# A vision tower with two attentions and a routed expert layer: the entry table made on the chip, and the second attention's products on 32-row tiles

## The chip, the core and the metric

One of the eight cores of a Trainium2 chip runs the whole program. The metric is the device time of one execution in microseconds (us), from the runs of the kernel before: 296.52 us in the median of three (295.13 to 296.82). A core has TensorE (PE; its weight loads are listed as PEld), VectorE (DVE), ScalarE (ACT), GpSimd (POOL) and SyncE (SP), and 16 DMA engines that all queues share.

## The reference

32 images of 3 x 84 x 84 are cut into 25 patches of 16 x 16; each patch becomes a token of 192 numbers, a class token is put ahead (26 tokens an image, 832 in all). Two blocks follow, all in fp32.

```python
h = tokens(x) + positions                       # 32 x 26 x 192
h = h + attn1(layernorm(h))                     # 12 heads of 16, causal, within an image
z = layernorm(h)
y = z + attn2(rms(z) * w1)                      # 12 query heads of 64, 3 key/value heads, rotary, causal
m = rms(y) * w2
gates = top2(softmax(m @ w_router))             # 2 of 16 experts, their weights made to sum to 1
out = h + y + sum_e gate_e * ((silu(m @ Wg[e]) * (m @ Wu[e])) @ Wd[e])
```

## The kernel before

**Tokens.** A tile of 128 rows holds four images of 32 rows each, 26 of them real. Eight tiles make four groups (g = 0 to 3) of two tiles. Stage A of a group is embedding and first attention in phases a1 to a8, stage B the second attention and the router in phases b1 to b8. Each engine has its own program; the phases are functions of the same names in each of them. `stages` (L386) weaves three pairs of stages, as LEAD and FOLLOW list them: (A0, A1), (B0, A2), (B1, A3). Phases of a pair alternate, with the third pair of phases swapped. Groups 2 and 3 of stage B follow in an order written out by hand (TensorE's is b1(2), b1(3), b2(2), ranks(0), b2(3), b3(2), b3(3), b4(2), fillers, b5(2), b4(3), b6(2) first tile, b5(3), b6(2) second tile, b6(3), b7, b8 of both, ranks(1)). Fillers are matmuls whose result nobody reads (`keep_busy`, L1251, 96 columns each).

**Second attention.** b3 makes scores and softmax with queries of four heads stacked (104 rows are 4 x 26). b4 (PE L1409) turns the probabilities of each tile and key head: 104 x 128 becomes keys on the partitions (four images of 32 keys), 104 columns of head and query. ACT (L774, copies at L781) and DVE (L1054, copies at L1062) spread them, one copy for each image, into a block-diagonal tile of 416 columns, whose other blocks GpSimd has zeroed. b5 (PE L1425) multiplies all 128 key rows of a tile with it: four matmuls of 416 moving columns (L1432) and four of 208 (L1438), with 64 output rows each, two side by side. ACT (L788, L793) and DVE (L1068) copy the result; b6 (L1449) is the output projection. An fp32 matmul is two instructions in the trace, so a group's b5 shows 8 and 8. b7 turns the normalised tokens, b8 (L1463) is the router: small matmuls of 16 columns.

**Routing.** For each half q of the tokens (four tiles), DVE's `choose` (L1096) finds the two best experts and their one-hots, PE's `ranks` (L1474) counts with two matmuls (a strictly lower triangle and all ones), ACT copies the counts, and `place` (L1117) makes the slot of every token and choice: expert, place in the expert's list. GpSimd's `scatter` (L615) writes gate, row and destination to that slot in the table `slots` in DRAM, with eight indirect DMAs for each half (L623). The table was cleared early by SP. SP then reads back one entry tile (128 slots) for each of the 16 experts in four DMAs (L480), later those of the further tiles with 12 small ones (L487). DVE also works out the list of further tiles (`eid_ready`, last operation L1189), which ACT, DVE, GpSimd and SP read into registers.

**Steps.** A step is a tile of 128 slots of one expert: 16 fixed ones, one for each expert, then up to 12 further ones, of which four run here. GpSimd gathers the tokens (L646, `gather` L644), eight steps ahead, and scatters the scaled result to `parts` (L652). PE (L1556) runs gate and up (L1523 in 64-row tiles, L1529), turns the next step's tokens (L1511, L1512), and multiplies down for the step before (L1553). Weights of the last eight fixed steps are loaded late (`load_late`, L369): four pairs from ACT's queue after `tokens_out`, four from SP's, spaced by gathers. At the end SP and ACT read `parts` back, DVE adds the residual, and the output is stored.

## Time and profile before

| what | value |
|---|---|
| runs, median (lowest, highest) | 296.52 us (295.13, 296.82) |
| profiled execution: time, span | 296.05 us, 294.1 us |
| busy in the span | PE 248.3, PEld 219.2, DVE 139.4, ACT 99.0, POOL 114.9 us |
| share of the chain that ended last | PE 43%, POOL 18%, issue 17%, DVE 11%, ACT 6%, DMA 3% |
| mean granted TensorE clock | 0.933 of 2.4 GHz |
| DMA | 29.84 MB, 101 GB/s in the mean |

Busy time is the sum of an engine's instructions without overlaps. The span runs from the first to the last instruction; the time of the execution has 1.95 us around it. In the chain each piece is followed back to what released it, and "issue" is time in which an engine waited for nothing that the profile shows. A timeline row gives start, duration, engine, line, output and input with shapes, the count, and in brackets the idle time ahead with its releaser.

### The profile page before, as it was taken

To read this page: it belongs to the slowest core of one execution; us is meant where nothing else is said; L and a number is where in the kernel's file an instruction comes from. 1 tells how busy PE (TensorE), PEld (TensorE's weight loads), DVE (VectorE), ACT (ScalarE), POOL (GpSimd) and SP (SyncE) were. 2 spreads that over 40 slices of the span, in tenths; PEclk is the share of its full clock that TensorE was granted. 3 is DMA by queue.
4 is the path that set the end of the run, shared out by engine and by line. 5 is a ranking of instruction groups with operands and counts; after the bars stand their busy time and mean duration, and the time that the engine had idled before them with its cause. 6 is when DMAs were issued, how large, how long until landed. Compare 5 with 4: busy or idle time off the path is not lost.

```text
span 294.1 us, 5219 instructions
## 1 busy us (share of the span) xinstructions
PE 248.3 (84%) x1969; PEld 219.2 (75%) x1969; DVE 139.4 (47%) x379; ACT 99.0 (34%) x270; POOL 114.9 (39%) x126
## 2 busy tenths in 40 slices
PE   8988998999898897998999997603899999999910
PEld 8886887879687685887998687603799889997710
DVE  0266636687535687356578852640133222322204
ACT  0937933036521146415323621000333333334400
POOL 6043022580022791013670057373755555542220
PEclk9999999899999999999999997555999999999995
DMA  7504992023000050010000003392339811110026
GB/s 280 239 6 138 404 403 102 0 79 138 2 22 2 0 214 2 0 25 1 2 0 0 3 4 84 104 355 74 71 66 350 332 54 56 54 42 28 29 68 228
DMA packets 15665, 29.84 MB, mean 101 GB/s; under 512 B 6068, under 2 KB 10276, under 8 KB 15380
## 3 DMA queue, kind: packets, MB, share of 16 engines
q1 hardware_dynamic: 10948, 20.43, 19.8%
q10 hardware_dynamic: 2304, 5.16, 5.0%
q0 software_dynamic: 2384, 3.86, 4.4%
q8 instruction: 19, 0.31, 0.4%
q14 instruction: 10, 0.08, 0.1%
HBM read 25.36 MB, written 4.09 MB: 100 GB/s over the span
## 4 chain that ended last, share of the span: by engine, by line
PE 43%; POOL 18%; issue 17%; DVE 11%; ACT 6%; DMA 3%; POOLq 0%; DVEq 0%; ACTq 0%
PE bank L1386 8%; POOL parts L652 6%; POOL front L646 6%; PE bank L1449 6%; PE bank L1264 4%; PE bank L1403 3%; PE bank L1254 3%; PE bank L1469 2%; POOL slots L623 2%; ACT probs_by_key L781 2%; PE bank L1243 2%; POOL experts L598 2%; PE bank L1463 2%; PE bank L1286 2%; PE bank L1432 2%
## 5 line engine op out<-in xcount | busy, mean ns | idle before, releaser
L1254 PE MATMUL bank<-constants 128*128 128x96 f32 x182 | 26.1, 306 | 14.9 <-DMA slots<-slot_contents,slot_index 14.9
L1254 PEld LDWEIGHTS bank<-constants 128*128 128x128 f32 x182 | 25.0, 220 | 15.2 <-DMA slots<-slot_contents,slot_index 15.0
L652 POOL DMA_INDIRECT parts<-front,probs_by_key x19 | 18.7, 983 | 33.7 <-DVE front L1210 33.7
L1386 PE MATMUL bank<-experts,front 96*96 96x208 f32 x160 | 30.5, 350 | 0.6 <-DVE experts L1033 0.6
L1200 DVE TENSOR_TENSOR probs_by_key<-bank,probs_by_key 128x128 f32<-128x128 f32 x48 | 11.2, 285 | 41.5 <-ACT probs_by_key L871 22.3
L1386 PEld LDWEIGHTS bank<-experts,front 96*96 96x96 f32 x160 | 27.1, 170 | 3.4 <-DVE experts L1033 1.0
L598 POOL TENSOR_TENSOR experts<-experts 96x416 f32<-96x416 f32 x20 | 22.4, 1128 | 12.3 <-DVE experts L1033 12.3
L1033 DVE TENSOR_TENSOR experts<-bank,constants 96x416 f32<-96x416 f32 x40 | 21.4, 581 | 10.9 <-PE bank L1386 5.6
L623 POOL DMA_INDIRECT slots<-slot_contents,slot_index x16 | 15.9, 994 | 25.2 <-DVE slot_index L1141 21.2
L1529 PE MATMUL bank<-probs_by_key,experts 128*128 128x128 f32 x192 | 25.7, 284 | 0.0
L1529 PEld LDWEIGHTS bank<-probs_by_key,experts 128*128 128x128 f32 x192 | 22.6, 191 | 1.9
L646 POOL DMA_INDIRECT front<-moe_in,probs_by_key x20 | 19.2, 962 | 10.1 <-issue 5.8
L1553 PE MATMUL bank<-experts,probs_by_key 128*128 128x192 f32 (+1 forms) x114 | 21.8, 327 | 0.7 <-ACT probs_by_key L879 0.7
L871 ACT ACTIVATE probs_by_key<-bank 128x128 f32<-128x128 f32 x48 | 11.6, 277 | 28.0 <-PE bank L1529 28.0
L540 POOL TENSOR_TENSOR rstd_a<-variance_a,constants 128x2 f32<-128x2 f32 (+1 forms) x8 | 6.9, 860 | 35.8 <-DVE variance_a L919 19.3
L860 ACT ACTIVATE probs_by_key<-bank 128x256 f32<-128x256 f32 x20 | 7.7, 384 | 33.3 <-PE bank L1512 33.3
L1553 PEld LDWEIGHTS bank<-experts,probs_by_key 128*128 128x128 f32 x114 | 18.1, 190 | 0.9 <-issue 0.9
L1210 DVE TENSOR_SCALAR front<-bank,probs_by_key 128x192 f32<-128x192 f32 x19 | 7.9, 417 | 17.1 <-PE bank L1553 17.1
L983 DVE TENSOR_TENSOR experts<-experts,constants 96x1248 f32<-96x1248 f32 x8 | 14.6, 1862 | 2.9 <-ACT experts L717 2.9
L1523 PE MATMUL bank<-probs_by_key,experts 64*128 64x128 f32 x192 | 15.0, 289 | 1.1 <-ACT probs_by_key L860 1.1
L540 POOL TENSOR_TENSOR rstd_b<-variance_b,constants 128x2 f32<-128x2 f32 x4 | 2.9, 715 | 33.1 <-DVE variance_b L1077 33.1
L1523 PEld LDWEIGHTS bank<-probs_by_key,experts 64*128 64x128 f32 x192 | 12.0, 187 | 4.7 <-issue 4.0
(191 smaller groups left out, 473.3 us busy)
## 6 DMA issues: line engine op xcount, KB each, us to landing
experts<-wgu SPq DMA_DIRECT2D x6, 768.0 KB, 6.3
patches<-xp SPq DMA_DIRECT2D x6, 384.0 KB, 5.3
experts<-wdn SPq DMA_DIRECT2D x1, 2304.0 KB, 13.3
experts<-wgu ACTq DMA_DIRECT2D x4, 576.0 KB, 7.7
experts<-wgu SPq DMA_DIRECT2D x4, 576.0 KB, 7.3
front<-fw SPq DMA_DIRECT2D x1, 1840.0 KB, 7.6
experts<-wdn ACTq DMA_DIRECT2D x4, 288.0 KB, 5.7
experts<-wdn SPq DMA_DIRECT2D x4, 288.0 KB, 5.7
```

The costliest lines, as they stand in the source:

```text
L598: pool.tensor_tensor(to, w.tmp[:, n % 2, :, 0], w.tmp[:, n % 2, :, 1], ALU.add).then_inc(rope_add, 1)
L623: pool.indirect_dma_start(slots, bass.IndirectOffsetOnAxis(sidx[:, k, t:t + 1], 0), pay[:, k, t, :], None).then_inc(scattered, 16)
L646: pool.indirect_dma_start(xy[:, j * D:j * D + D], None, moe_in, bass.IndirectOffsetOnAxis(entry[:, j * 3 + 1:j * 3 + 2].bitcast(I32), 0)). ...
L652: pool.indirect_dma_start(parts, bass.IndirectOffsetOnAxis(entry[:, j * 3 + 2:j * 3 + 3].bitcast(I32), 0), xy[:, j * D:j * D + D], None).t ...
L983: last = dve.tensor_tensor(w.kbd[:, c], w.k1[:, c].unsqueeze(2).to_broadcast([C, GI, HC, S]), const("head_of_row", C).unsqueeze(1).unsquee ...
L1033: last = dve.tensor_tensor(w.tmp[:, n % 2, m], eo, turn[:, m].unsqueeze(2).to_broadcast([C, 2, GI, S]), ALU.mult)
L1254: mm(bank[:, 0:96], eye, eye[:, 0:96], start=True, stop=True)
L1386: last = mm(w.ps[(2, 3, 0)[n % 3]][0:C, CT * e:CT * e + CT], wqk2[:, k, (n + 4) % 5, e, :], real(w.fTb, k), start=(k == 0), stop=(k == 1))
L1449: last = mm(w.ps[(3, 0)[t]][:, 0:D], w.ot2a[:, k, t, :] if k < R else w.ot2b[:, k - R, t, :], wout[:, k, :], start=(k == 0), stop=(k == 5))
L1523: mm(banks[half][c][:, 0:128], big[rows, a + 2 * FF + 128 * c:a + 2 * FF + 128 * c + 128], xT[rows, 128 * half:128 * half + 128], start=Tr ...
L1529: mm(banks[half][c][:, 0:128], big[:, b:b + 128], xT[:, 128 - 128 * half:256 - 128 * half], start=False, stop=True)\
L1553: last = mm(ps[5][:, 0:D], hT[j % 2][:, 128 * k:128 * k + 128], w, start=(k == 0), stop=(k == NF - 1))
```

## The change

**Second attention.** ACT and DVE copy the turned probabilities in one operation each, without spreading them (`pT2`); the block-diagonal tile and its zeroing are gone. b5 makes one matmul for each tile, key head and image, of 32 key rows, 64 output rows and 104 columns (16 of them), or 52 columns (16 more). Each image writes its own PSUM bank. ACT then copies two banks, DVE two, 624 columns each, once all are done.

**Table.** `scatter`, the DRAM table, its clearing and the read-back are gone. The ranks are accumulated over tiles by matmuls (5 for the first half, 6 for the second, in place of 2) and read from PSUM in the second half. DVE makes from each slot a one-hot of 128 columns (`spot`), GpSimd multiplies the expert one-hots by row numbers and by gates (`payload_rows`, `payload_gates`), and PE multiplies both: the result, folded by one more matmul, holds row, destination and gate of each slot on its partition. The same is done for the further tiles inside steps 6 and 7, with DVE's part spread over steps 1 to 7. All eight late weight pairs are issued by SP, each behind a gather. New fillers: 3 ahead of b8(2) and b8(3), 5 and 6 around ranks(1), and 10 in place of 16 ahead of the first step.

```diff
 def b4(g):                                     # ACT
-    for i in range(IPT):
-        rows = slice(32 * i, 32 * i + 32)
-        last = act.activation(w.pbd[rows, 0:2, :, i, :].rearrange("p g t n -> p (g t) n"),
-                              w.ps[2][rows, 0:4 * 104].rearrange("p (a n) -> p a n", a=4), ACT.Copy)
-    last.then_inc(pbd_a, 1)
+    act.activation(w.pT2[:, 0:2 * GT * R * S], w.ps[2][:, 0:2 * GT * R * S], ACT.Copy).then_inc(pbd_a, 1)
 def b4(g):                                     # DVE
-    for i in range(IPT):
-        rows = slice(32 * i, 32 * i + 32)
-        last = dve.tensor_copy(w.pbd[rows, 2, :, i, :], w.ps[3][rows, 0:2 * 104].rearrange("p (a n) -> p a n", a=2))
+    dve.tensor_copy(w.pT2[:, 2 * GT * R * S:], w.ps[3][:, 0:GT * R * S]).then_inc(pbd_d, 1)
 def b5(g):                                     # PE
     for t in range(GT):
         for n in range(2):
-            last = mm(w.ps[t][64 * n:64 * n + 64, 0:IPT * R * S], w.v2[:, t, 64 * n:64 * n + 64],
-                      w.pbd[:, n, t].rearrange("p i n -> p (i n)"), start=True, stop=True,
-                      tile_position=(0, 64 * n))
-        last.then_inc(pv2_done, 1)
+            for i in range(IPT):
+                rows = slice(32 * i, 32 * i + 32)
+                mm(attended[64 * n:64 * n + 64, i, t, 0:R], w.v2[rows, t, 64 * n:64 * n + 64],
+                   probs[rows, n, t], start=True, stop=True, tile_position=(32 * i, 64 * n))
...
 def b5(g):                                     # ACT; DVE the same with 2:4
-    act.wait_ge(pv2_done, g * 3 + 1)
...
+    act.wait_ge(pv2_done, g + 1)
+    act.activation(w.ot2_by_image[:, 0:2], w.by_image[:, 0:2], ACT.Copy).then_inc(ot2_a, 1)
 def ranks(q):                                  # PE
-    if q:
-        keep_busy(ps[5], 8)
     pe.wait_ge(ohs_ready, q + 1)
...
+    mm(ps[5][:, RANKS:], const("before"), ohs[:, q].rearrange("p t e -> p (t e)"), start=True, stop=False)
+    for t in range(RT):
+        last = mm(ps[5][:, RANKS + (t + 1) * E:], const("ones"),
+                  ohs[:, q, t].unsqueeze(1).to_broadcast([128, RT - t, E]),
+                  start=False, stop=(q == 0 and t == RT - 1))
+    if q:
+        last = mm(ps[5][:, RANKS:], const("ones"),
+                  first_sum[:, :].unsqueeze(1).to_broadcast([128, RT + 1, E]), start=False, stop=True)
+def table(n, q):                               # PE, n = 0 rows, 1 gates
+    pe.wait_ge(pay_set, q + 1)
+    for k in range(TOPK):
+        pe.wait_ge(spot_ready, q * TOPK + k + 1)
+        for t in range(RT):
+            last = mm(ps[n][32 * t:32 * t + 32, 0:128],
+                      pay[:, q, k * RT + t].rearrange("p v e -> p (v e)"), spot[:, q, k, t],
+                      start=(q == 0 and k == 0), stop=(q == 1 and k == TOPK - 1), tile_position=(0, 32 * t))
+def fold(n):
+    pe.wait_ge(table_ready, n + 1)
+    mm(ps[3 + n][:, 0:2 * E], tables[n], const("fold"), start=True, stop=True).then_inc(fold_done, 1)
 # PE, after b7(2)
+keep_busy(ps[7], 3)
 b8(2)
 b7(3)
+keep_busy(ps[7], 3)
 b8(3)
+table(0, 0)
+keep_busy(ps[7], 5)
 ranks(1)
-pe.wait_ge(scattered, 16 * TOPK * TILES)
-keep_busy(ps[7], 16)
+keep_busy(ps[7], 6)
+table(0, 1)
+table(1, 0)
+fold(0)
+table(1, 1)
+fold(1)
+keep_busy(ps[7], 10)
+pe.wait_ge(rows_in, 2)
+pe.wait_ge(gates_in, 1)
 x_turn(0)
 # DVE, place(q): after the slot
+for k in range(TOPK):
+    dve.tensor_tensor(spot[:, q, k], ramp.unsqueeze(1).to_broadcast([128, RT, 128]),
+                      slot[:, q, k * RT:k * RT + RT].unsqueeze(2).to_broadcast([128, RT, 128]),
+                      ALU.is_equal).then_inc(spot_ready, 1)
 # DVE, after place(1)
+dve.wait_ge(fold_done, 1)
+dve.tensor_scalar(ent_rows[:, 0, 0:E], ps[3][:, 0:E], float(TOKENS), None, ALU.add).then_inc(rows_in, 1)
...
 # SP
-for n in range(LATE // 2, LATE):
-    j = FIRST + 2 * (n - LATE // 2) - 1
+for n in range(LATE):
+    j = max(0, FIRST + 2 * (n - LATE // 2) - 1)
     sp.wait_ge(gathered[j % GATHERS], (j // GATHERS + 1) * 16)
     load_late(sp, n)
 # ACT
+copy_table(0)
+copy_table(1)
-for n in range(LATE // 2):
-    load_late(act, n)
 act.wait_ge(eid_ready, 1)
 # PE, step(j)
+if j == OVER + 1: pe.wait_ge(over_ready, 1)
+if j == OVER + 2: pe.wait_ge(over_read, 1)
...
 x_turn(min(j + 1, STEPS - 1))
+if j == OVER: over_table()                     # OVER = 6; 16 matmuls of 128 columns, 32-column tiles
+if j == OVER + 1: over_fold()
```

## Rows read from the trace of the kernel before

**Rows 1.** The page: its head line.

```profile
span 294.1 us, 5219 instructions
```

**Rows 2.** The chain that ended last, in order of time: start, us, what.

```profile
191.51 0.97 POOL slots L623
...
200.49 2.77 DMA slots<-slot_contents,slot_index
203.28 1.64 DMA probs_by_key<-slots
```

**Rows 3.** The timeline of the routing, from the router's matmuls to the first step.

```profile
177.38 1.06 PE L1463 MATMUL bank<-front,experts 96*128 96x16 f32 x8 [0.98 <-ACT experts L808]
182.21 1.89 PE L1463 MATMUL bank<-front,experts 96*128 96x16 f32 x8 [0.68 <-ACT experts L808]
...
186.42 0.22 DVE L1115 TENSOR_TENSOR one_hot_sum<-one_hot 128x64 f32<-128x64 f32 x1
...
190.54 0.17 DVE L1141 TENSOR_TENSOR slot_index<-slot,constants 128x8 int32<-128x8 f32 x1
...
191.49 0.48 DVE L1171 TENSOR_TENSOR patches<-expert_tiles,constants 128x256 f32<-128x256 f32 x1
...
194.72 0.38 DVE L1189 CAST lists<-lists_f 1x37 int32<-1x37 f32 x1
...
209.74 0.94 PE L1523 MATMUL bank<-probs_by_key,experts 64*128 64x128 f32 x12 [0.62 <-ACT probs_by_key L860]
```

**Rows 4.** Windows: stretch, length, each engine's busy time (instructions), granted clock, DMA.

```profile
184.00:188.00 4.00, 4.00 (x20) 4.00 (x20) 2.76 (x20) 0.21 (x1) 2.24 (x3) 0.50 0.32 80
203.00:207.00 4.00, 3.69 (x17) 3.70 (x18) 0.00 (x0) 0.00 (x0) 0.99 (x1) 0.50 0.28 6
222.00:240.00 18.00, 18.00 (x163) 16.27 (x162) 5.51 (x20) 5.54 (x21) 9.80 (x10) 1.00 0.72 270
```

**Rows 5.** The timeline of the steps: the first expert matmuls of two neighbouring ones.

```profile
216.50 0.94 PE L1523 MATMUL bank<-probs_by_key,experts 64*128 64x128 f32 x12
...
220.10 0.94 PE L1523 MATMUL bank<-probs_by_key,experts 64*128 64x128 f32 x12
```

**Rows 6.** The timeline of group 0's second attention beside group 2's first.

```profile
72.67 2.07 ACT L781 ACTIVATE probs_by_key<-bank 32x416 f32<-32x416 f32 x4 [0.76 <-PE bank L1420]
72.68 1.31 PE L1312 MATMUL bank<-experts 128*32 128x156 f32 x32
...
74.79 1.62 PE L1432 MATMUL bank<-probs_by_key,experts 128*64 128x416 f32 x8 [0.80 <-ACT probs_by_key L781]
...
76.03 0.73 ACT L734 ACTIVATE experts<-experts 128x624 f32<-128x624 f32 x1 [1.29 <-DVE experts L941]
76.24 0.87 PE L1438 MATMUL bank<-probs_by_key,experts 128*64 128x208 f32 x8
...
77.83 4.17 PE L1449 MATMUL bank<-front,attended 128*128 128x192 f32 x24
```

**Rows 7.** The timeline: values' products of the first attention, group 2.

```profile
81.92 1.51 PE L1343 MATMUL bank<-experts 128*32 128x64 f32 x48
```

**Rows 8.** The timeline of the second attention of groups 2 and 3.

```profile
159.72 1.94 PE L1254 MATMUL bank<-constants 128*128 128x96 f32 x16
...
160.55 1.51 DVE L1062 COPY probs_by_key<-bank 32x208 f32<-32x208 f32 x4
...
162.21 1.62 PE L1432 MATMUL bank<-probs_by_key,experts 128*64 128x416 f32 x8 [0.55 <-DVE probs_by_key L1062]
...
165.47 2.19 PE L1449 MATMUL bank<-front,attended 128*128 128x192 f32 x12
```

**Rows 9.** The timeline around the first half's ranks.

```profile
143.07 0.33 PE L1482 MATMUL bank<-one_hot_sum,constants 128*128 128x64 f32 x2
...
143.47 1.52 PE L1374 MATMUL bank<-front,experts 96*128 96x192 f32 x8
```

**Rows 10.** DMA issues by line: queue, kind, count, median us to landing.

```profile
front<-moe_in,probs_by_key POOLq DMA_INDIRECT x20, 2.7
```

More of the change, by code:

```diff
@@ L56 @@
 _n = 0
-for _name, _w in (("pos", D), ("who", 128), ("eye", 128), ("neghalf", 2 * GT), ("number", TILES), ("spare", TABLE_TILES),
+for _name, _w in (("pos", D), ("who", 128), ("eye", 128), ("neghalf", 2 * GT),
                   ("mask1", S), ("head_of_row", HC),
                   ("group_of_row", G), ("turn", 4 * S), ("before", 128), ("ones", 128),
-                  ("unrouted", 1), ("trash", TOPK * TILES), ("expert_slots", E), ("steps", MOST), ("less", E * E),
-                  ("iota", E), ("tile_iota", LISTED)):
+                  ("unrouted", 1), ("steps", MOST), ("less", E * E),
+                  ("ramp", 128), ("fold", 2 * E), ("rows", 2 * KT * 2), ("apart", STEPS)):
     _C[_name] = (_n, _w)
@@ L116, in build_tower @@
         rc = [sb("rowrecip_a", [128, NR]), sb("rowrecip_b", [128, NR])]
-        ps = [ctx.enter_context(nc.psum_tensor(f"bank{i}", [128, 512], F32)) for i in range(8)]
+        banks = ctx.enter_context(nc.psum_tensor("banks", [128, 8, 512], F32))
+        ps = [banks[:, i, :] for i in range(8)]
         def const(name, rows=128):
@@ L247, in build_tower @@
         hT = [under(FF) for _ in range(2)]
-        entry = under(STEPS * 3)
+        tables = [under(128) for _ in range(2)]
+        pay_at = at[0] - 2 * 128 - 4 * FF
+        pay_rows, pay_gates = [
+            by_key[:, pay_at + 2 * KT * 2 * E * n:pay_at + 2 * KT * 2 * E * (n + 1)]
+            .rearrange("p (q a v e) -> p q a v e", q=2, a=KT, v=2) for n in range(2)]
+        assert 2 * 2 * KT * 2 * E <= 4 * FF
+        spot_at = _F["wqk2"][0]
+        assert spot_at >= E * D and 2 * KT * 128 <= 5 * 2 * C * 2 + 2 * D
+        spot = front[:, spot_at:spot_at + 2 * KT * 128].rearrange("p (q k t r) -> p q k t r", q=2, k=TOPK, t=RT)
         at = [0]
@@ L1126, in place @@
                 if q == 0:
-                    then(dve.tensor_copy(cum[:, 0, :], const("expert_slots")))
-                dve.wait_ge(ranks_read, q + 1)
-                for i in range(RT):
-                    then(dve.tensor_tensor(cum[:, RT * q + i + 1, :], ranks[:, (RT + i) * E:(RT + i + 1) * E],
-                                           cum[:, RT * q + i, :], ALU.add))
-                then(dve.tensor_tensor(rank[:, :], ranks[:, 0:RT * E],
-                                       cum[:, tiles, :].rearrange("p t e -> p (t e)"), ALU.add))
@@ L1480, in ranks @@
                     pe.wait_ge(v2_ready, 3)
-                flat = ohs[:, :, :].rearrange("p t e -> p (t e)")
-                mm(ps[5][:, RANKS:RANKS + RT * E], const("before"), flat, start=True, stop=True)
-                mm(ps[5][:, RANKS + RT * E:RANKS + 2 * RT * E], const("ones"), flat,
-                   start=True, stop=True).then_inc(ranks_done, 1)
+                pe.wait_ge(sum_set, 1)
+                mm(ps[5][:, RANKS:], const("before"), ohs[:, q].rearrange("p t e -> p (t e)"), start=True, stop=False)
@@ new lines, in fold, with over_table @@
+            def fold(n):
+                pe.wait_ge(table_ready, n + 1)
+                mm(ps[3 + n][:, 0:2 * E], tables[n], const("fold"), start=True, stop=True).then_inc(fold_done, 1)
+            def over_table():
+                pe.wait_ge(sg_ready, OVER * NF + 1)
+                pe.wait_ge(over_pay, 2)
+                pe.wait_ge(over_spot, 2)
+                for q in range(2):
+                    for k in range(TOPK):
+                        for t in range(RT):
+                            last = mm(ps[0][32 * t:32 * t + 32, 128:256],
+                                      pay_over[:, q * KT + k * RT + t].rearrange("p v e -> p (v e)"), spot[:, q, k, t],
+                                      start=(q == 0 and k == 0), stop=(q == 1 and k == TOPK - 1),
+                                      tile_position=(0, 32 * t))
+                last.then_inc(over_done, 1)
@@ L1486, in _, with over_fold @@
+            def over_fold():
+                pe.wait_ge(sg_ready, (OVER + 1) * NF + 1)
+                mm(ps[0][:, 128:128 + 2 * E], tables[0], const("fold"), start=True, stop=True).then_inc(over_folded, 1)
             stages([a1, a2, a3, a4, a5, a6, a7, a8], [b1, b2, b3, b4, b5, b6, b7, b8])
```

346 lines of the change are left out of this document (192 added, 154 removed).

## The prediction

> **What bounds it now.** I read the page first: the profiled execution spans 294.1 us [rows 1] and took 296.05 us, 1.95 more than its span and 0.47 under the median of the runs shown, 296.52. Then the chain of waits in order of time, to see which engine carries each stretch. Up to 184 us it is TensorE, step by step through two attentions. Then comes a stretch that computes almost nothing: eight scatters leave GpSimd one behind the other from 191.51, the last lands at 203.26, the table is read back until 204.9, and only then can tokens be gathered [rows 2]. The timeline gives this stretch its length. The last router matmul ends at 182.21 + 1.89 = 184.10 and the first expert matmul starts at 209.74 [rows 3]: 25.6 us. Third, windows for the clock: TensorE has half its clock (1.2 GHz) in 184 to 188 although it is busy in all of them, and in 203 to 207; after that it has 2.4 GHz [rows 4]. From 209.74 on the steps follow each other every 3.60 us [rows 5] with no gap in TensorE, and GpSimd, which issues two indirect transfers of about 1 us in each, keeps up. So the steps are bound by TensorE; what is saved ahead of them arrives at the end undiminished.
>
> **Part 1, the turned probabilities and values' products, stages paired with a first attention (groups 0 and 1).** Before, ACT needs 2.07 us for four copies, while TensorE runs 1.31 us of the other group's scores (to 73.99) and then stands until 74.79 [rows 6]. One copy of the same 416 columns costs one of the four, 0.52, and is over at 73.2, so the products start at 73.99: 0.8 earlier. They were 16 instructions, from 74.79 to 77.11 (2.32 us) [rows 6]; they become 64 (32 matmuls, two passes each). No row has tiles small in both directions. The nearest has 32-column tiles and 64 moving columns: 48 in 1.51 us, 31 ns each [rows 7]; the scores' 32 in 1.31 are 41 ns each [rows 6]. I take 31, as most of the new ones are that thin: 2.0 us; at 41 it would be 2.6. Then the outputs: 624 columns on ACT and as many on VectorE, at most 1.5 times the 0.52 of 416, about 0.8, which now all lie behind the last product. They hide beside the first attention's transposes, which wait for the exp at 76.03 [rows 6]; that exp itself comes about 0.6 earlier, since VectorE has one copy in place of four ahead of its row maxima. So copies and transposes are both over at about 77.0, where the output projection started at 77.83. That is 0.8 us, and group 1 has the same pattern: **-1.6**.
>
> **Part 2, groups 2 and 3, which have no partner.** The products of group 2 waited at 162.21 for VectorE's four copies (1.51 us from 160.55), behind eight filler matmuls over at 161.66 [rows 8]. One copy is over at 160.9, so the fillers are now the last: 0.55 saved. ACT is free for group 3's exp sooner, and the products take 2.0 for 2.3, so by the same walk the projection of group 2's first tile starts at 164.6 instead of 165.47 [rows 8]; group 3's products give 0.3 more: **-1.15**. The memsets taken from GpSimd lay beside all this and give nothing; its new payload products (four of 256 columns, about 1 us each) are done before TensorE asks for them. In ranks(0), four instructions took 143.07 to 143.47 [rows 9]; now there are ten, on an engine without gaps: **+0.6**.
>
> **Part 3, from group 3's projection to the router's end.** Three fillers now stand in each of the two waits for ACT's copy. The router took 1.06 us at full clock for group 2 and 1.89 for group 3 [rows 3]: the clock had fallen in between, after waits of about 1 us. With the waits filled it probably stays up until the router's end; that gives 0.8 on the router and 0.4 on the transposes: **-1.2**. If it falls all the same, the six instructions of filler last longer than the wait they stand in: +0.6.
>
> **Part 4, the table.** I count from the router's end. Choosing ends with the one-hot sum at 186.64, 2.54 later [rows 3], as before. The ranks are 12 instructions of about 0.1 [rows 9] and a tail of 0.3: 4.2 (one by one at the router's full-clock pace of 0.13 [rows 3]: 4.3). VectorE's two small operations of 128 columns: VectorE gives 0.22 for 64 and 0.48 for 256 [rows 3], so 0.31 each: 4.9. The two one-hots of 512 columns, on the same line 0.83 each: 6.5. The last eight matmuls and a tail 0.6, ACT's copy 0.4, the fold behind 16 instructions of the gates' table 1.0, VectorE's conversion 0.3: about 8.8. GpSimd starts 0.80 after VectorE's index is ready (190.71 to 191.51) [rows 2, 3]: 9.6. A gather lands in 2.7 [rows 10]: 12.3, and 1.0 later, after the transposes and their copy, the first expert matmul starts: 13.3. Beside it runs the list of the extra tiles, which ACT awaits before its first copy: 16 small VectorE operations took 4.4 us (190.71 to 195.10) [rows 3]; 13 of them stand behind the conversion, 3.6, to 12.4. It is level with the gather and costs nothing, or up to 1. All this at full clock. At half clock fillers cost about 0.22 [rows 4] for 0.12 [rows 8] and the small matmuls twice as much. Then the ranks start at 3.6 behind table(0, 0) and its fillers, the second fillers end at 9.2, the fold is done at 12.3, and the ten last fillers hold the first transposes until 18.8: 20. The stretch is sparse (waits of 0.9 us, matmuls of few columns), as the one was after which the clock had fallen, so I take a fall in its middle, with the last fillers bringing it back: 1.3 more than the full-clock walk, 14.6. Against 25.6 that is **-11.0** (bounds -5.6 and -12.3).
>
> A rule of the Trainium skill speaks against this part and part 1: TensorEngine Tiling (Array Packing), Key Properties, has a change of the tiling mode drain the engine. If each of about ten new changes of mode between here and the first step cost a matmul's latency of 0.2 to 0.3 us, part 4 would be 2 to 3 us smaller, and the total 286. The rows do not show such a toll clearly: each step of 3.60 us changes mode twice with TensorE busy throughout [rows 5].
>
> **Part 5, the steps.** The table of the extra tiles adds 32 instructions to step 6, at 34 to 41 ns [rows 6, 7], and a fold to step 7: **+1.3**. VectorE gets about 7 us of new work spread over steps 1 to 7; it is busy 5.5 of 18 us there [rows 4], so a piece of 2 us fits into a step but for some tenths. The four late weight loads that left ACT's queue for SP's, and the four already there, now start when the first gather has landed. ACT's queue had nothing behind them; SP's has lost the table's clearing and 16 small reads ahead of them. The transfers of steps 222 to 240 ran at 270 GB/s [rows 4] without slowing a step; 8 x 864 KB at that rate are 26 us, the first is due after eight steps, 28.8 us. Nothing.
>
> **Sum:** -1.6 - 1.15 + 0.6 - 1.2 - 11.0 + 1.3 = -13.05 us. From 296.05 that is 283.0, from the median 283.5.
>
> **Rivals.** (a) *The clock stays low* from 180 us to the first steps. For: in 184 to 188 full business did not bring it back [rows 4]. Against: the fillers from 203 to 207 did, and the stretch now has no idle gap of 15 us. Then part 3 is +0.6, part 4 -5.6, the sum -5.85 and the total 290.7. (b) *Slower:* tiles of 32 rows and 64 columns do not overlap. Every matmul instruction would then take its whole duration, some 0.3 us; 64 of them are 19 us in place of 2.3, four times: +67, so 350. It decides from 31 + 13/(4 x 64) x 1000 = 82 ns an instruction on, where the whole gain is eaten. For: no row has such tiles. Against: column tiles reach 31 ns [rows 7], and the four images write four different banks. (c) *The late weights are late:* under 240 GB/s the loads outlast the eight steps, and step 8 waits; with gathers and scatters on the same engines some 3 us, 286.5. Against: the first half is needed one step at a time.
>
> **Chances.** The forecast's case 0.77, (a) 0.12, (b) 0.05, (c) 0.06. In the forecast's case the ends are -14.4 (parts 3 and 4 at their best, clock never down) and about -9 (clock down for most of part 4, products at 41 ns, list on the path): 282 to 287.5. The range reaches to (a), 291, and 2 us below the best, since the prices of the thin tiles and of the one-hots come from their nearest rows: 280 to 291. A measurement of this kernel can tell about 0.5% (1.5 us) from no change. Only (b) ends slower; faster by more than that 0.93, same 0.02, slower 0.05.
>
> **What would show it.** The products: 64 instructions in about 2.0 us and starting right behind the other group's scores. Projections of groups 0 and 1 each 0.8 earlier. The stretch from router's end to first expert matmul near 14.6, no scatter in it, and the granted clock in it saying which walk holds. Steps still at 3.60, step 6 longer by 1.1, no wait at step 8. Wrong it would be if the products take over 3 us, if ACT's first copy waits long for the list, or if the first expert matmul comes later than 18 us behind the router.

## The result and the profile after

The changed kernel took **279.28 us** in the median of five runs (278.78 to 283.30), the kernel before 296.82 on the same chip (295.13 to 297.21). The ratio is 0.943, 95% interval 0.937 to 0.948: 17.5 us less. Runs more than 1.5% above the fastest of the same kernel (here the one of 283.30) stand in the medians and ranges of this document, but not in the ratios. The profiled execution took 281.31 us with a span of 279.5, so it is one of the longer ones. A later run of the same kernel (after_again, below) gave a profile of 277.4 us; both stand in the table, since they differ in one place that matters.

| stretch, us | before | forecast of the difference | after | difference | after_again | difference |
|---|---|---|---|---|---|---|
| group 0: first transpose of probabilities to output projection | 5.83 | -0.8 | 4.87 | -0.96 | 4.88 | -0.95 |
| group 1: the same | 5.82 | -0.8 | 4.85 | -0.97 | 4.86 | -0.96 |
| ranks of the first half | 0.40 | +0.6 | 1.04 | +0.64 | 1.04 | +0.64 |
| groups 2 and 3: first transpose to router of group 2 | 18.25 | -1.15 | 17.92 | -0.33 | 16.22 | -2.03 |
| router of group 2 to router's end | 6.72 | -1.2 | 5.09 | -1.63 | 5.11 | -1.61 |
| router's end to first expert matmul | 25.64 | -11.0 | 12.40 | -13.24 | 12.41 | -13.23 |
| first expert matmul to the end | 84.36 | +1.3 | 86.10 | +1.74 | 85.94 | +1.58 |
| all the rest | 147.1 | 0 | 147.2 | +0.15 | 146.9 | -0.1 |
| span | 294.1 | -13.05 | 279.5 | -14.6 | 277.4 | -16.7 |

The timeline of group 0 in the kernel after, TensorE and one instruction of ACT (start, duration, line, operation, shapes, count, idle time ahead), answers to [rows 6]:

```profile
72.33 0.76 PE L1453 MATMUL banks<-constants,probs 104*128 104x104 f32 x6 [0.26 <-DVE probs L1029]
73.01 1.30 PE L1345 MATMUL banks<-experts 128*32 128x156 f32 x32
74.24 0.61 PE L1469 MATMUL banks<-probs_by_key,experts 32*64 32x104 f32 x32
74.65 0.60 PE L1475 MATMUL banks<-probs_by_key,experts 32*64 32x52 f32 x32
...
75.69 0.73 ACT L717 ACTIVATE experts<-experts 128x624 f32<-128x624 f32 x1 [2.17 <-DVE experts L923]
...
76.52 0.85 PE L1364 MATMUL banks<-constants,experts 128*128 128x128 f32 x6 [1.26 <-issue]
77.20 1.63 PE L1486 MATMUL banks<-front,attended 128*128 128x192 f32 x9
```

The 64 small instructions start right behind the other group's scores and are over at 75.25: 1.01 us, where 2.0 were forecast. The first of the second line starts 0.41 after the first of the first, so 32 instructions take 13 ns each. Only a part of this arrives: TensorE then stands 1.26 us. Its transposes start 0.10 behind the end of the first attention's exp on ACT (75.69 + 0.73), which the forecast had named as what they wait for.

The timeline from the router's end (179.94 + 1.06 = 181.00) to the first step answers to [rows 3]:

```profile
179.94 1.06 PE L1500 MATMUL banks<-front,experts 96*128 96x16 f32 x8
...
183.09 0.23 DVE L1095 TENSOR_TENSOR one_hot_sum<-one_hot 128x64 f32<-128x64 f32 x1
...
184.98 0.29 DVE L1115 TENSOR_TENSOR picked<-one_hot,banks 128x128 f32<-128x128 f32 x1 [0.94 <-PE banks L1523]
185.30 0.29 DVE L1117 TENSOR_REDUCE slot<-picked 128x8 f32<-128x128 f32 x1
185.62 1.29 DVE L1120 TENSOR_TENSOR front<-constants,slot 128x512 f32<-128x512 f32 x2
...
187.46 0.28 ACT L792 ACTIVATE probs_by_key<-banks 128x128 f32<-128x128 f32 x1 [5.34 <-PE banks L1534]
187.79 0.41 PE L1542 MATMUL banks<-constants,probs_by_key 128*128 128x32 f32 x2
...
188.60 0.17 DVE L1153 SCALAR_TENSOR_TENSOR entry_rows<-banks,empty_rows_apart 128x16 int32<-128x16 f32 x1
...
189.40 1.18 POOL L628 DMA_INDIRECT front<-moe_in,entry_rows  x1 [4.66 <-DVE entry_rows L1153]
...
191.86 0.17 DVE L1171 CAST lists<-lists_f 1x25 int32<-1x25 f32 x1
...
192.36 0.30 PE L1597 MATMUL banks<-constants,front 128*128 128x128 f32 x1 [0.50 <-DMA front<-moe_in,entry_rows]
...
193.40 0.94 PE L1609 MATMUL banks<-probs_by_key,experts 64*128 64x128 f32 x12 [0.63 <-ACT probs_by_key L838]
```

No scatter is left. The chain runs through choosing, ranks, one-hots, products, ACT's copy, fold and VectorE's index to GpSimd, whose gather ends the last wait. The list of further tiles (191.86 + 0.17) is ready before the gather lands: it costs nothing.

Windows of the kernel after (stretch, length, busy us of PE, PEld, DVE, ACT and POOL with instructions, granted clock, DMA share, GB/s) answer to [rows 4]:

```profile
162.00:164.00 2.00, 1.12 (x7) 0.96 (x8) 1.87 (x4) 0.70 (x2) 0.43 (x1) 0.91 0.00 0
164.00:166.00 2.00, 2.00 (x8) 2.00 (x8) 1.86 (x7) 0.01 (x1) 0.62 (x1) 0.50 0.00 0
...
180.00:184.00 4.00, 3.49 (x40) 3.10 (x40) 2.71 (x20) 0.20 (x1) 0.60 (x1) 1.00 0.64 160
184.00:188.00 4.00, 3.75 (x55) 3.12 (x54) 2.25 (x7) 0.28 (x1) 0.64 (x2) 1.00 0.53 172
188.00:192.00 4.00, 3.47 (x40) 3.00 (x39) 3.12 (x14) 0.28 (x1) 2.14 (x2) 1.00 0.10 25
```

The clock is full through the whole stretch in which the forecast had it fall, and half at 164 to 166, in groups 2 and 3, where the forecast had not. Group 2's projection there took 3.87 us for 12 instructions; in after_again it did not fall, and that is the 1.7 us between the two profiles' fourth rows.

In the steps, one place answers to [rows 5]: the step that makes the table of the further tiles.

```profile
214.56 0.94 PE L1609 MATMUL banks<-probs_by_key,experts 64*128 64x128 f32 x12
...
217.18 1.08 PE L1552 MATMUL banks<-front,patches 128*32 128x128 f32 x32
...
219.37 0.94 PE L1609 MATMUL banks<-probs_by_key,experts 64*128 64x128 f32 x12
```

It is 4.81 us long for 3.60, the next one 3.82. The first step is 3.16, as before, the others 3.60. The late weights arrive between 195 and 215 us at 366 GB/s with TensorE busy 19.53 of 20 us.

### The profile page after: what moved, and what is told of

Read it like the earlier page. It is cut to its first block, busy times and chain, and to the rows that moved or that the text cites. A ratio compares the mean times of both kernels' runs of the same rounds, so it can differ in the third digit from the quotient of the medians.

```text
span 279.5 us, 5713 instructions
## 1 busy us (share of the span) xinstructions
PE 245.4 (88%) x2283; PEld 219.5 (79%) x2283; DVE 141.0 (50%) x376; ACT 91.9 (33%) x253; POOL 98.6 (35%) x102
## 4 chain that ended last, share of the span: by engine, by line
PE 51%; DVE 16%; POOL 14%; issue 11%; ACT 4%; DMA 3%; POOLq 0%; DVEq 0%; ACTq 0%
PE banks L1486 6%; PE banks L1419 5%; PE banks L1615 5%; PE banks L1297 4%; POOL experts L573 4%; POOL parts L634 4%; PE banks L1436 3%; PE banks L1639 3%; PE banks L1609 3%; PE banks L1506 3%; POOL rstd_a L528 2%; DVE experts L908 2%; POOL front L628 2%; PE banks L1345 2%; POOL experts L578 2%
## 5 line engine op out<-in xcount | busy, mean ns | idle before, releaser
L634 POOL DMA_INDIRECT parts<-front,entry_rows x19 | 20.2, 1064 | 31.4 <-DVE front L1235 31.1
L1419 PE MATMUL banks<-experts,front 96*96 96x208 f32 x160 | 29.3, 339 | 1.3 <-DVE experts L1015 1.3
L1419 PEld LDWEIGHTS banks<-experts,front 96*96 96x96 f32 x160 | 25.9, 163 | 4.0 <-DVE experts L1015 2.0
L573 POOL TENSOR_TENSOR experts<-experts 96x416 f32<-96x416 f32 x20 | 23.6, 1187 | 13.3 <-DVE experts L1015 13.3
L1015 DVE TENSOR_TENSOR experts<-banks,constants 96x416 f32<-96x416 f32 x40 | 21.4, 581 | 11.3 <-PE banks L1419 5.9
L1615 PE MATMUL banks<-probs_by_key,experts 128*128 128x128 f32 x192 | 25.7, 284 | 0.0
L1615 PEld LDWEIGHTS banks<-probs_by_key,experts 128*128 128x128 f32 x192 | 22.6, 191 | 1.9
L628 POOL DMA_INDIRECT front<-moe_in,entry_rows x20 | 19.5, 975 | 12.4 <-issue 5.2
L1287 PE MATMUL banks<-constants 128*128 128x96 f32 x188 | 23.4, 276 | 0.0
L1639 PE MATMUL banks<-experts,probs_by_key 128*128 128x192 f32 (+1 forms) x114 | 22.0, 329 | 0.7 <-ACT probs_by_key L857 0.7
L1287 PEld LDWEIGHTS banks<-constants 128*128 128x128 f32 x188 | 22.1, 192 | 0.4 <-issue 0.2
L1486 PEld LDWEIGHTS banks<-front,attended 128*128 128x128 f32 x72 | 13.3, 212 | 0.3 <-issue 0.2
```

The source lines that it names most:

```text
L573: pool.tensor_tensor(to, w.tmp[:, n % 2, :, 0], w.tmp[:, n % 2, :, 1], ALU.add).then_inc(rope_add, 1)
L628: pool.indirect_dma_start(xy[:, j * D:j * D + D], None, moe_in, bass.IndirectOffsetOnAxis(ent_rows[:, 0, j:j + 1], 0)).then_inc(gathered[j ...
L634: pool.indirect_dma_start(parts, bass.IndirectOffsetOnAxis(ent_rows[:, 1, j:j + 1], 0), xy[:, j * D:j * D + D], None).then_inc(y_out, 16)
L1015: last = dve.tensor_tensor(w.tmp[:, n % 2, m], eo, turn[:, m].unsqueeze(2).to_broadcast([C, 2, GI, S]), ALU.mult)
L1287: mm(bank[:, 0:96], eye, eye[:, 0:96], start=True, stop=True)
L1419: last = mm(w.ps[(2, 3, 0)[n % 3]][0:C, CT * e:CT * e + CT], wqk2[:, k, (n + 4) % 5, e, :], real(w.fTb, k), start=(k == 0), stop=(k == 1))
```

## Experiments

The times are medians. The kernel before, on the same chip beside them, took 294.91 us for attn_only, table_only, fill_gap and pay_late, 295.95 for after_again, best and the two without fillers, and 295.62 for the other four; each ratio is against it.

### The two halves of the change apart

`attn_only` is the kernel before with the second attention of the kernel after and no more; `table_only` is the kernel after with the second attention of the kernel before.

```diff
 # attn_only, against before: b4 and b5 on ACT, DVE and PE; pbd and its memsets gone
-    last.then_inc(pbd_a, 1)                    # four copies
+    act.activation(w.pT2[:, 0:2 * GT * R * S], w.ps[2][:, 0:2 * GT * R * S], ACT.Copy).then_inc(pbd_a, 1)
...
 # table_only, against after: the same lines the other way round
```

> The kernel before with only the second attention changed; table, scatters and read-back as before. Theory: the four groups save 0.97 + 0.97 and about 2 us where the clock holds (0.3 where it falls in groups 2 and 3), so 293 to 295 us against 296.5; the 64 product instructions take about 1.0 us a group. Rival (the attention part is what carried the unforeseen 4 us): 290 us or less.

> The changed kernel with the second attention as before (spread copies, block-diagonal tile, 16 product instructions). Theory: the table brings 13.2 us between the router and the first expert matmul, 1.6 ahead of it through the new fillers, and costs 0.6 in the first ranks and 1.5 to 1.7 in the steps: 12.5 us, so about 284 us. Rival (the table's stretch is only so short because the attention ends earlier or leaves the clock up): the stretch is over 14.6 us and the time over 286.

attn_only: 290.64 us, ratio 0.988 (0.982 to 0.994), 4.3 us less than before. Its profile has groups 0 and 1 at 4.87 and 4.86, groups 2 and 3 at 15.81 with the clock full from 158 to 178, so **-2.4** against the 18.25 of before, and the routing at 24.51, all scatters in it. table_only: 284.89 us, ratio 0.965 (0.960 to 0.970), 10.0 less. Groups 0 to 3 stand at 5.82, 5.83 and 18.25 as before, the ranks at 1.03, router to router's end at 5.11, the routing at 12.39. The two ratios multiplied give 0.953, the whole change on the chip of after_again 0.950 (0.944 to 0.956): the halves add up within what can be told. The routing is as short without the new attention as with it, and groups 2 and 3 are at least as short without the new table. The expectations for the times, 293 to 295 and about 284, were missed by 2.4 and met within 1 us.

The stretches of the two profiles do not simply add up. The router's 1.6 us less stand in both, since the clock stayed full there in both, and attn_only has another 1.1 in the routing for the same reason. And both spans (289.1 and 283.2) are about 2 us longer than their stretches let expect: behind TensorE's last instruction they take 14.6 and 14.4 us, where the kernel before took 12.6 and the kernel after 12.9, with the read-back of `parts` at 5.7 and 5.4 us for 3.4 and 3.7. Neither edit touches this code, and no run shows the reason; over all profiles this end takes 12.6 to 14.6 us.

The timeline of attn_only, TensorE alone, shows what the second attention of groups 2 and 3 is worth when nothing disturbs it:

```profile
157.34 0.76 PE L1388 MATMUL banks<-constants,probs 104*128 104x104 f32 x6 [0.35 <-DVE probs L1019]
...
159.81 0.61 PE L1404 MATMUL banks<-probs_by_key,experts 32*64 32x104 f32 x32
...
161.74 0.76 PE L1388 MATMUL banks<-constants,experts 104*128 104x104 f32 x6 [0.92 <-DVE experts L1019]
162.55 2.19 PE L1421 MATMUL banks<-front,attended 128*128 128x192 f32 x12
...
165.61 2.22 PE L1421 MATMUL banks<-front,attended 128*128 128x192 f32 x12
```

In the kernel before, group 2's first transpose is at 159.13, its projection at 165.47 [rows 8], and the projection of group 3 follows here:

```profile
169.84 2.22 PE L1449 MATMUL bank<-front,attended 128*128 128x192 f32 x12
```

Group 2's projection starts 5.21 behind the first transpose in place of 6.34, 1.13 less, and group 3's 3.06 behind group 2's in place of 4.37, 1.31 less.

### What disturbs groups 2 and 3: the idle gap, and GpSimd beside VectorE

In the kernel after TensorE stands 1.35 us ahead of group 3's transposes (161.47 to 162.82), and the clock falls behind that gap in the profiled execution. Two experiments follow, each a small edit. `fill_gap` fills the gap with ten fillers. `pay_late` moves GpSimd's payload products of the first half behind its stage of group 2.

```diff
 # fill_gap, PE b4(g)
-    keep_busy(w.ps[3], (0, 14, 4, 0)[g])
+    keep_busy(w.ps[3], (0, 14, 4, 10)[g])
 # pay_late, POOL
+b6(2)
 payload_rows(0)
...
-b6(2)
```

> The changed kernel with ten fillers on TensorE between the products of group 2 and the turned probabilities of group 3, where it stood idle for 1.35 us and had half its clock from about 163.8 to 167.1. Theory (the fall is due to that idleness): full clock there in every execution, the profiled execution 1.7 us shorter than the changed kernel's 281.3 profiled one and the spread between executions smaller, median about 278.9. Rival (the fall has nothing to do with that gap): same as the changed kernel, 279.3, the half clock still there in some executions.

> The changed kernel with GpSimd's payload products of the first half moved behind its work for group 2. Theory (GpSimd's product at 161.5 held up VectorE's weighing of group 3, 1.30 in place of 0.88 us, over a port that both share): that weighing is back at 0.88, group 3's transposes start 0.4 us earlier, 278.9 us. Rival (VectorE's 1.30 has another cause): it stays at 1.30 and the time is the same.

fill_gap: 280.39 us (279.80 to 280.75), ratio 0.950 (0.946 to 0.955). The clock is full in every window from 158 to 168, and the mean clock of all six runs is 0.980 to 0.984; but group 3's transposes start at 163.61, 5.72 behind group 2's (4.83 in the kernel after): the fillers last longer than the wait. Groups 2 and 3 take 16.80 us, between the 17.92 of the kernel after and the 16.22 of after_again. The median is 1.5 above the expected 278.9. pay_late: 279.90 us (278.87 to 281.31), ratio 0.949 (0.945 to 0.954), 1.0 above its expectation. The kernel after was not run beside these two on their chip, and by the ratios neither can be told from it (0.943, and 0.950 in after_again), so what follows is read from the rows. Here are the two kernels side by side, first the kernel after, then pay_late:

```profile
161.46 1.30 DVE L1029 TENSOR_TENSOR experts<-experts,rowrecip_a 104x312 f32<-104x312 f32 x2
...
161.55 0.88 POOL L601 TENSOR_TENSOR probs_by_key<-one_hot,constants 128x256 f32<-128x256 f32 x1 [8.40 <-PE banks L1475]
...
162.82 0.75 PE L1453 MATMUL banks<-constants,experts 104*128 104x104 f32 x6 [1.35 <-DVE experts L1029]
...
163.63 3.87 PE L1486 MATMUL banks<-front,attended 128*128 128x192 f32 x12
```

```profile
161.32 0.88 DVE L1029 TENSOR_TENSOR experts<-experts,rowrecip_a 104x312 f32<-104x312 f32 x2
...
162.26 0.76 PE L1453 MATMUL banks<-constants,experts 104*128 104x104 f32 x6 [0.93 <-DVE experts L1029]
...
163.07 2.19 PE L1486 MATMUL banks<-front,attended 128*128 128x192 f32 x12
```

The same two VectorE operations take 1.30 us while GpSimd's runs and 0.88 without it; GpSimd's takes 0.88 beside them and 0.62 alone (at 183.40). The 0.42 lies wholly on the path: transposes 4.41 behind group 2's for 4.83. The Trainium skill, SBUF — State Buffer, "SBUF: two separate sides", has VectorE and GpSimd share a pair of ports as an exclusive lock when VectorE's operation has two inputs in SBUF and GpSimd's reads SBUF; this trace agrees in that each holds up the other, though together they take 1.30, less than the 1.50 of one behind the other (0.88 + 0.62).

> The changed kernel with the first half's payload products behind GpSimd's work for group 2, and four fillers in the gap that is then 0.95 us long. Theory: no half clock in groups 2 and 3, group 3's weighing at 0.88 us: 277 to 278.5 us and a small spread. Rival (the two gains overlap, or the fillers delay the transposes): same as the changed kernel.

`best` takes pay_late with four fillers in the gap in place of ten (`(0, 14, 4, 4)`): 279.60 us (279.05 to 279.94), ratio 0.947 (0.942 to 0.952). After_again, on the same chip, is at 280.22 (279.03 to 281.44). The medians differ by 0.6 us, 0.2%, which is not told apart, and the expected 277 to 278.5 is missed. The spread is 0.9 us in place of 2.4, over six runs each. That the fillers did this is not shown: the mean clocks of the runs overlap (0.977 to 0.984, and 0.975 to 0.985), and the end behind TensorE's last instruction alone varies by 2 us between profiles.

### The kernel after once more, and the fillers taken out

> The changed kernel, unaltered, as the measure for the other three on the same chip: 279.3 to 280. The stretch from the last router matmul to the first expert matmul 12.4 us and steps of 3.60 with 4.81 and 3.82 for steps 6 and 7, whatever the clock does in groups 2 and 3.

After_again: 280.22 us, ratio 0.950 (0.944 to 0.956), 0.2 above what was expected. Its clock is full from 158 to 172, with a gap of the same 1.35 us in front. So have four other profiles (act_loads, no_fill3, no_fill_route, over_twice), and the clock stays full there in all of them. So the fall in groups 2 and 3 is a matter of the execution, not of the kernel: one profile of six with this gap shows it. That the gap is its cause is not shown, nor that fillers in the gap prevent it, since the other five have no fall without them either.

```diff
 # no_fill3, PE, ahead of b8(2) and of b8(3)
-keep_busy(ps[7], 3)
 # no_fill_route, PE
-keep_busy(ps[7], 5)                             # ahead of ranks(1)
-keep_busy(ps[7], 6)                             # behind it
-keep_busy(ps[7], 10)                            # ahead of the first gather's wait
```

> The changed kernel without the three fillers ahead of each of the two last routers. Theory of the prediction (the fillers hold the clock until the router's end): the clock falls at about 179 us in most executions as it did in the kernel before, and the time is 1.5 to 2.5 us longer. Rival (whether it falls there depends on the moment, not on these fillers; the attention change alone also reached the router's end at full clock): same within 0.5 us.

> The changed kernel without the fillers of the table's stretch (5 and 6 around the second ranks, 10 ahead of the first step). Theory (they keep the clock up through the stretch): the clock falls in it, the stretch grows from 12.4 to 14 us or more and the first one or two steps run at half clock, 2 to 4 us more in all. Rival (the table's own matmuls are enough): 12.4 us and the same time.

no_fill3: 283.88 us (280.57 to 286.43), ratio 0.956 (0.947 to 0.964), 3.7 more than after_again where 1.5 to 2.5 were expected, though the intervals of the two ratios overlap, so the times alone do not decide. In its profile the clock is 0.51 at 176 to 180, router to router's end takes 6.77 for 5.11, and the routing 15.45 for 12.41. Two of its executions, at a mean clock of 0.977 and 0.979, took 281.6 and 280.6, so it doesn't fall each time. The three fillers (six instructions) ahead of each router do not make it faster; with them it met the full clock in all eleven profiles that have them, and without them in one of three (attn_only, but not no_fill3 and the kernel before). attn_only, which lacks them, took 5.10, as its clock stayed up.

no_fill_route: 284.99 us (282.32 to 287.02), ratio 0.963 (0.956 to 0.970), 4.8 more. Every one of its runs has a mean clock of 0.954 or less. Its windows:

```profile
180.00:184.00 4.00, 2.21 (x25) 1.95 (x17) 2.67 (x20) 0.20 (x1) 1.24 (x2) 0.65 0.51 129
184.00:188.00 4.00, 2.48 (x32) 1.91 (x36) 2.21 (x6) 0.15 (x1) 0.00 (x0) 0.50 0.53 160
188.00:192.00 4.00, 2.85 (x32) 1.78 (x24) 1.63 (x8) 0.40 (x2) 1.31 (x2) 0.50 0.00 0
192.00:196.00 4.00, 1.76 (x12) 1.42 (x14) 1.35 (x7) 1.61 (x2) 3.09 (x4) 0.50 0.59 151
```

The routing takes 15.02 us (+2.6) and the first step 4.71 in place of 3.16 (+1.55). Expected were 14 us or more for the stretch and 2 to 4 in all. So the forecast's fall of the clock exists without the fillers, and the fillers, of which it knew, prevent it.

### The price of the thin tiles

Three kernels for the durations themselves.

```diff
 # same_tile, PE b5: the loop over images outermost, so that neighbours use the same 32 rows
-for t in range(GT):
+for i in range(IPT):
     for n in range(2):
-        for i in range(IPT):
+        for t in range(GT):
             mm(...)
...
 # products_twice, PE b5: all products made twice
+for _ in range(2):
 # over_twice, PE over_table: the table of the further tiles made twice
-for q in range(2):
+for q in (0, 1, 0, 1):
```

> The changed kernel with its products ordered by image first, so that eight matmuls (16 instructions) in a row go to the same 32 rows, in place of rows that change with every matmul. Theory (the 13 ns an instruction comes from row tiles working at the same time, each with its own instructions waiting): order matters, since 16 instructions in a row on one row tile cannot all overlap; the 64 instructions take 1.5 to 2.5 us in place of 1.0. Rival (instructions are taken far enough ahead for any order, or each is simply short): 1.0 us again.

> The changed kernel with each group's 64 product instructions issued twice, the second time over the first with the same result. Theory (beside a first attention the products have 1.2 us of slack up to the exp that the transposes wait for, alone in groups 2 and 3 they have it only for group 2): groups 0 and 1 start their projection 0.1 to 0.3 us later, group 3's products cost 1.0: +1.2 to +1.8 us in all. Rival (the products are on the path everywhere): +4 us.

> The changed kernel with the 16 matmuls of the further tiles' table in step 6 made twice. Theory (they stand in TensorE's way in full, at 34 ns an instruction): step 6 takes 4.81 + 1.0 = 5.8 us, no other step changes. Rival (of the 1.21 us that step 6 is longer a good part is waiting, on the gates' first part or the one-hots): 5.3 us or less, or step 7 grows as well.

The timeline of same_tile, TensorE, group 0 (the first and the last products, with such pieces all between them):

```profile
74.36 0.58 PE L1469 MATMUL banks<-probs_by_key,experts 32*64 32x104 f32 x8
...
76.05 0.44 PE L1473 MATMUL banks<-probs_by_key,experts 32*64 32x52 f32 x8
76.63 0.84 PE L1364 MATMUL banks<-constants,experts 128*128 128x128 f32 x6
77.48 1.38 PE L1484 MATMUL banks<-front,attended 128*128 128x192 f32 x7
```

The same 64 instructions take 2.13 us, 33 ns each, for 1.01. The kernel's one execution took 282.55 us; no verdict rests on that, since the products' own rows carry it. Of the 1.1 us only 0.17 reach the projection in groups 0 and 1 (5.04 and 5.04 for 4.87 and 4.85): the wait for the exp takes the rest. The Trainium skill, TensorEngine Tiling (Array Packing), Key Properties, has different tiles execute in parallel; the trace agrees, with 13 ns when neighbours lie on different rows and 33 when they lie on the same.

products_twice, the same stretch:

```profile
74.21 0.61 PE L1470 MATMUL banks<-probs_by_key,experts 32*64 32x104 f32 x32
74.62 0.55 PE L1476 MATMUL banks<-probs_by_key,experts 32*64 32x52 f32 x27
...
75.38 0.58 PE L1476 MATMUL banks<-probs_by_key,experts 32*64 32x52 f32 x30
76.48 0.85 PE L1364 MATMUL banks<-constants,experts 128*128 128x128 f32 x6 [0.52 <-issue]
77.16 1.63 PE L1487 MATMUL banks<-front,attended 128*128 128x192 f32 x9
```

64 more instructions cost 0.74 us (75.96 for 75.22), 12 ns each, and nothing of it arrives in group 0: the projection is 4.87 behind the first transpose either way. In group 1 it is 5.22 for 4.85. In groups 2 and 3 the stretch is 16.54 for the 16.22 of after_again: group 3's projection starts 3.79 behind group 2's for 3.06, and 0.42 comes back, since GpSimd's payload product now starts behind VectorE's two operations, which take 0.88. That makes some 0.7 us in all, where 1.2 to 1.8 were expected. The kernel took 280.18 us (279.89 to 281.99), ratio 0.950 (0.944 to 0.956): doubling the products cannot be told from the kernel after. over_twice has its step at 5.67 us for 4.81, so 32 instructions of 128 columns cost 0.86, 27 ns each; its one execution took 281.36 us.

From the two doublings comes a bound on what it costs to change into a block of tiles and out of it. The first 32 table instructions cost step 6 1.21 us, the second 0.86: 0.35 more. The first 64 products took 1.01, the second 0.74: 0.27 more, a good part of it the usual end of a last matmul. The Trainium skill, TensorEngine Tiling (Array Packing), Key Properties, has a change of mode drain the engine: such a remainder leaves room for that, and no run here separates it. At the 2 to 3 us that the prediction worked out for it the routing would have been longer than the full-clock walk, and it is 0.9 shorter.

### The late weights back on ACT's queue

```diff
 # SP
-for n in range(LATE):
+for n in range(LATE // 2, LATE):
 # ACT, behind both table copies
...
+act.wait_ge(tokens_out[0], 2 * 16 * IPT)
+act.wait_ge(tokens_out[1], 2 * 16 * IPT)
+for n in range(LATE // 2):
+    load_late(act, n)
```

> The changed kernel with the first four late weight pairs issued by ScalarE behind its two table copies, as the kernel before did, in place of SyncE behind the first gathers. Theory (the loads' place costs nothing in the changed kernel, since the first is due at step 8, and moved ahead they only collide with the first gather): the first gather lands later, the stretch from the last router matmul to the first expert matmul is 12.6 to 14 us, the time the same or 1 us more. Rival (the move to SyncE was what delays something): steps 1 to 8 or the end come earlier, 279 us or less.

act_loads: 284.85 us (282.62 to 286.00), ratio 0.963 (0.956 to 0.970), 4.6 more than after_again's 280.22 on another chip and 4.7 more than products_twice on the same; at most 1 more was expected. Its timeline and windows:

```profile
186.89 0.33 ACTq L388 DMA_DIRECT2D experts<-wdn  x1
...
187.30 1.18 POOL L628 DMA_INDIRECT front<-moe_in,entry_rows  x1 [4.64 <-DVE entry_rows L1159]
...
192.84 0.44 PE L1603 MATMUL banks<-constants,front 128*128 128x128 f32 x1 [3.06 <-DMA front<-moe_in,entry_rows]
...
194.13 1.65 PE L1615 MATMUL banks<-probs_by_key,experts 64*128 64x128 f32 x12 [0.62 <-ACT probs_by_key L844]
```

```profile
190.00:192.00 2.00, 0.00 (x0) 0.00 (x0) 0.00 (x0) 0.00 (x0) 1.66 (x2) 1.00 1.07 379
192.00:194.00 2.00, 0.66 (x2) 0.29 (x2) 0.00 (x0) 0.39 (x2) 1.18 (x2) 0.63 0.93 359
194.00:196.00 2.00, 1.87 (x13) 1.68 (x14) 0.00 (x0) 1.28 (x1) 0.60 (x1) 0.50 1.02 282
```

The first load goes out 0.4 us ahead of the first gather. From the gather's issue to the first transpose it is 5.54 us in place of 2.96; TensorE stands 3.06 us, all 16 DMA engines are full, the clock falls behind the stand, and the first step takes 5.40 in place of 3.16. The routing is 15.20. So 2.6 of the 5.0 us that routing and first step are longer is the transfers' own price; the first step's 2.2 go with the half clock.

## Why the prediction was right and where it was wrong

The direction and the mechanism were right: most of the gain is the wait for the scatters, which is gone. The time was 4.2 us too high and the measured median lies 0.7 us below the range. The step that failed is in part 4, the fall of the clock; beside it some sizes were wrong.

**Part 1** (-1.6, measured -1.93 on both groups). The products' price was wrong by a factor of two, 31 ns an instruction where 13 were measured, because the nearest row had 32-column tiles on the same 128 rows, and the new ones lie on four different sets of rows. The step that followed held it in bounds: the exp of the first attention is what the transposes wait for, as the prediction said, and same_tile and products_twice show that 1.1 us more or 0.7 more in the products moves group 0 by 0.17 and by nothing.

**Part 2** (-1.15, measured -2.4 undisturbed, -2.0 in after_again, -0.3 in the profiled execution). These groups have no partner, so here the error of the 31 ns arrives, but in group 3 alone. There attn_only has 1.31 less where 0.3 was forecast. In group 2 it has 1.13 where 0.87 was forecast: TensorE then stands 0.92 us and waits for VectorE, which takes the rest. Two things went against the part that the prediction had costed at nothing. GpSimd's payload product was said to be done before TensorE asks for it, which is true, but it makes VectorE's operations beside it 0.42 longer. And the clock fell behind the gap ahead of group 3's transposes in the profiled execution, 1.7 us; it did not in the five other profiles that have the gap of 1.35 us. The ranks, +0.6, came out at +0.64.

**Part 3** (-1.2, measured -1.63). Right in kind: the clock stays full up to the router's end, and without the fillers it falls in some executions.

**Part 4** is the step that failed, in its last choice: "so I take a fall in its middle, with the last fillers bringing it back: 1.3 more than the full-clock walk, 14.6". It measured 12.40, with no fall in any window, and 12.37 to 12.43 in the eight other profiles of kernels that keep the table, the fillers and the order of the loads. The reason given, that the stretch is sparse, did not look at what stands in it: with 10, 12 and 20 instructions of fillers TensorE is busy 3.5 to 3.8 of every 4 us there. no_fill_route, without them and busy 1.8 to 2.9, has the fall and costs 15.02. The walk itself was 0.9 too long. Against the walk's marks, counted from the router's end: one-hot sum 2.3 (2.54), slots 4.6 (4.9), one-hots 5.9 (6.5, since they took 0.65 each and not 0.83), index 7.8 (8.8, since the fold waited hardly at all for the gates' table: it started 0.05 behind ACT's copy), gather issued 8.4 (9.6), landed 11.4 (12.3, 2.96 where 2.7 were taken), first expert matmul 12.4 (13.3). So the bound of -12.3, which was this walk, was no bound either.

**Part 5** (+1.3, measured +1.43 in steps 6 and 7: 1.21 and 0.22). The rest of the last row of the table, 0.3, lies from the last scatter to the end (12.2 us for 11.9); the first step is 3.16 in both kernels. The late weights cost nothing, as said, yet the reason was incomplete: their move behind the first gather is not an edit with no effect but one that the short routing needs. On ACT's queue four of them cost 4.6 us.

**Rivals.** (a), the clock stays low to the first steps, was priced at 290.7; it does not come about with the fillers. Its price was not measured: the nearest profile, no_fill3's, has half clock from 176 to 188 with the fillers of the routing in place, a routing of 15.45 and a median of 283.88, but there the clock is full again from 190 on. no_fill_route stays at half clock into the first step, but without the fillers that in the prediction's working hold the first transposes until 18.8. (b), tiles that do not overlap, is out: 13 ns against the 82 from which it decides, and 33 in same_tile's order. (c), late weights late, is out: with the transfers at 366 GB/s the only longer steps are 6 and 7, and step 8 has its 3.60.

**Why the range missed.** Its lower end was 2 us below the forecast's best case, 282. Between 282 and the measured time lie 2.7 us. The rows of after_again show 2.35 of them: 0.3 in part 1, 0.9 in part 2 (the products' size), 0.4 in part 3, 0.9 of the walk in part 4 and 0.1 in all the rest, less 0.3 for the steps. The remainder lies between profiled executions and medians. Four sizes were wrong in the same direction, and the walk's full price had been taken for a bound.

## What to carry to other kernels

Before putting a fall of the clock into a forecast, go through what TensorE does in that stretch from the rows, fillers included; here a run without the fillers is what showed their part. One profile can hold a fall that the next execution of the same kernel has not, so a second profile is worth its price. Fillers that outlast the wait in which they stand delay the path (by 0.9 us here). Small matmuls that contract over 32 rows should be ordered so that neighbours lie on different rows (13 ns an instruction here for 33); what is next on the path (here an exp) decides whether that is seen. When a table or index arrives earlier than before, look at every transfer that used to run in the old wait: it may now meet the first gather.

## What was not expected of the hardware

- 32 x 64 tiles in fp32: 64 instructions of 104 and 52 columns in 1.01 us, and 12 to 13 ns for each further one; 33 ns when neighbours share their rows. Tiles of 128 x 32 with 128 columns: 27 ns.
- A VectorE operation with two inputs in SBUF beside one of GpSimd: two of them took 1.30 us for 0.88, GpSimd's 0.88 for 0.62.
- The first gather beside weight loads that fill the DMA engines: 5.54 us from issue to the matmul that waits for it, for 2.96.
- The same kernel runs with and without a fall of the clock in one place, behind a gap of 1.35 us in TensorE's work: spans of 279.5 and 277.4. One of six profiles with this gap shows the fall.
- The end of the program, unchanged by any edit, takes 12.6 to 14.6 us behind TensorE's last instruction, from profile to profile.
